# Experts' first layer and values as fp16 products, the second sequence loaded first, the first decays spread by TensorE

## The chip, the cores and the metric

The kernel runs on the 8 cores of one Trainium2 chip, as one program in which every core works on its own two of the 16 sequences; no core waits for another. The metric is the device time of the slowest core, in microseconds. The engines of a core are TensorE (PE, with its weight loads PEld), VectorE (DVE), ScalarE (ACT), GpSimd (POOL) and SyncE (SP), which issues most of the DMAs.

## The reference

The input x is 16 sequences of 512 tokens of 256 features. The reference computes a residual layer of gated delta-rule attention and a residual layer of experts:

```python
q, k, v = silu(conv(x @ w_q)), silu(conv(x @ w_k)), silu(conv(x @ w_v))   # x here: layernorm(x); 16 heads
beta = sigmoid(x @ w_b) * 2.0
g = -exp(A_log) * softplus(x @ w_a + dt_bias)            # the decays
for t in tokens:                                         # per sequence and head
    S = S * exp(g_t)
    S = S + k_t outer ((v_t - k_t @ S) * b_t)
    o_t = (q_t * scale) @ S
x = x + layernorm((rmsnorm(o) * norm_w * silu(x @ w_g)) @ w_out)

V = x @ Wv.T + bv                                        # experts, 8 of them, 2 chosen per token
score = layernorm(V @ Wg.T + bg) + sigmoid(alpha) * layernorm(norm(Wp V) / sqrt(8))
w, sel = softmax of the two best scores
delta = sum over e of w_e * (silu(V @ W1[e].T + b1[e]) @ W2[e].T + b2[e])
x = x + layernorm(V + delta)
```

## The kernel before, in words

The 16 heads of each of a core's two sequences are taken in 8 pairs, so there are 16 items, i = 0 to 15. An item passes through stages: *a*, the projections to q, k and v by fp16 products, the convolution by taps on VectorE and silu; *b*, the decays, the keys and an inverse of 128x128 triangles per chunk by six levels of doubling (`b_M`, `b_V`, `b_U` and their evictions `b_Me`, `b_Ve`, `b_Ue`); *c*, the recurrence over the four chunks, the gate and the output projection. The work is laid out in slots; the stages of an item lie in successive slots, so each slot holds parts of up to four items. A steady slot takes some 30.7 us.

Ahead of the slots stands a first part, in FIRST_ORDER and SLOT_0_ORDER. SP issues x of the first sequence, the constants, the weights, x of the second sequence and more, in one queue. `n_bn` to `n_xT` normalise x and transpose it by TensorE (L592), `n_ab` projects it to z, the inputs of the decays and betas (L616): the first sequence starts the sum in a bank, the second closes it. The `g_` steps turn z into decays: an exponential and a logarithm, a turn by TensorE, running sums by a product with a triangle of ones (L698, L702), then a store of the row sums to memory (`g_scratch`). From there SP loads them back, broadcast over the partitions: `grow` (the sums as rows, L479) and `gam` (sums at the ends of chunks, L486). `b_sel` (POOL, L903) masks grow with a triangle, `b_E0` and `b_E1` (ACT, L910) take the exponentials of four units each, `b_kw` and `b_gam` and what follows scale the keys by them. `warm` steps are products with no use but to keep TensorE busy: L1524, on a bank that nobody reads.

Behind item 15 follow a draining slot and a last slot, in which the experts run in four quarters q (two sequences by two halves of 256 tokens): a layernorm of the attention's output (`x_`, `y_` steps), a turn by TensorE (`y_turn`, L1301) and its copy to f32 (`y_xT`), then `q_mm` for the scores with a square root by a power on POOL (`q_cn`, L1333), the first layer `h_mm` (L1339) and the values `o_V`, both f32 products on that copy, the router (`r_`, `t_` steps), and the second layer and final layernorm (`o_` steps).

What stands when on an engine is set by tables of step names with a lag, written out in full for the first slots, the steady slots, the draining slot and the last one. A function for each stage yields the name of its next step, and `issue_slot` goes through the table and advances the function that waits for that name:

```python
    for name in lag_of:
        if name in pending:
            thread, lag = pending.pop(name)
            park(thread, lag, advance(thread, True))
```

So each engine's queue holds its instructions in the order of the table; an engine takes them strictly in that order and waits at each for its semaphores (`s.need`, `s.done`) and banks.

## Time and profile before

| | us |
|---|---|
| median of three runs | 597.14 |
| lowest and highest | 595.49 and 597.57 |
| the profiled execution | 595.36 |
| its span, slowest core (2) | 594.1 |
| spans of cores 0 to 7 | 587.5, 591.7, 594.1, 590.1, 591.3, 586.6, 589.9, 593.2 |
| TensorE busy on core 2 | 558.8 (94%) |
| VectorE busy | 537.3 (90%) |
| ScalarE busy | 477.6 (80%) |
| GpSimd busy | 342.4 (58%) |

The span is the time from a core's first instruction to its last. A busy TensorE is an engine with an instruction under way; matmuls are pipelined, so its share is not that of its peak. The shares are means over the whole span; the first 95 us and the last 50 look different from the steady slots between them. The granted clock is given as a share of full speed: 1.0 is 2.4 GHz, 0.5 the lower level of 1.2 GHz.

### The profile page before, as it was taken

How to read it: one execution, taken by the hardware profiler on the slowest of the kernel's cores; microseconds unless marked ns; L12 is line 12 of the kernel's file. 1: busy time of each engine (PE TensorE's matmuls, PEld its weight loads, DVE VectorE, ACT ScalarE, POOL GpSimd, SP SyncE). 2: the span in 40 equal slices, each digit the busy share in tenths (PEclk: the TensorE clock that was granted, in tenths of full speed). 3: DMA queues.
4: the chain of work that ended last, by engine and by line, in shares of the span. 5: the costliest groups of instructions: out<-in, count | busy, mean ns of one | idle time of the engine just before them, and what ended most of it. 6: DMA issues, size and time to landing. Idle time of an engine off the chain costs nothing.

```text
span 594.1 us, 18801 instructions; the slowest of 8 cores (586.6 to 594.1 us)
## 1 busy us (share of the span) xinstructions
PE 558.8 (94%) x6071; PEld 459.1 (77%) x6071; DVE 537.3 (90%) x1362; ACT 477.6 (80%) x1463; POOL 342.4 (58%) x503
## 2 busy tenths in 40 slices
PE   4686899999999999999999999999999999999996
PEld 3373678888888888888888888888888888877875
DVE  3477999999999999999999999999999999879898
ACT  3546889998999899898989899889998888864440
POOL 2204583756575656665665667555765564654851
PEclk9898999999999999999999999999999999999998
DMA  7041112030302011010202030203010200000001
GB/s 206 22 123 39 49 68 75 1 87 2 73 15 59 31 57 31 24 65 20 69 6 82 2 87 2 87 2 86 3 51 2 68 2 16 2 3 1 2 0 72
DMA packets 26432, 25.12 MB, mean 42 GB/s; under 512 B 2617, under 2 KB 21570, under 8 KB 26338
## 3 DMA queue, kind: packets, MB, share of 16 engines
q1 hardware_dynamic: 25266, 23.82, 13.6%
q8 instruction: 53, 0.87, 0.6%
q14 instruction: 41, 0.34, 0.2%
q10 hardware_dynamic: 1072, 0.10, 0.1%
HBM read 22.80 MB, written 1.11 MB: 40 GB/s over the span
## 4 chain that ended last, share of the span: by engine, by line
PE 81%; DVE 7%; POOL 3%; issue 3%; ACT 3%; DMA 2%; SPq 0%; DVEq 0%; POOLq 0%; ACTq 0%
PE ps_a L795 13%; PE ps_a L1225 7%; PE ps_b L935 7%; PE ps_a L967 6%; PE cs L1123 5%; PE co L1151 5%; PE b L1048 4%; PE co L1150 4%; PE bu L1085 4%; PE cs L1138 4%; PE cs L1107 4%; PE b L1033 4%; PE co L1198 3%; PE ps_b L951 2%; POOL e_rv L1333 1%
## 5 line engine op out<-in xcount | busy, mean ns | idle before, releaser
L810 DVE SCALAR_TENSOR_TENSOR cv<-ps_a,taps,cv 128x511 f32<-128x511 f32 (+2 forms) x192 | 141.6, 741 | 11.3 <-ACT cv L803 10.5
L1053 ACT CAST tt<-b 128x256 f16<-128x256 f32 x192 | 75.7, 394 | 21.7 <-PE b L1048 21.6
L1217 POOL TENSOR_TENSOR yT_lo<-yT,yT_hi 128x256 f16<-128x256 f32 x64 | 43.3, 677 | 83.5 <-ACT yT_hi L1210 83.5
L1041 DVE TENSOR_TENSOR m<-b,const 128x256 f16<-128x256 f32 x192 | 79.5, 414 | 7.5 <-PE b L1033 6.1
L1090 ACT CAST tt<-bu 128x256 f16<-128x256 f32 x192 | 76.2, 397 | 1.0 <-PE bu L1085 0.7
L803 ACT ACTIVATE cv<-ps_a,taps 128x512 f32<-128x512 f32 x64 | 44.4, 695 | 23.7 <-PE ps_a L795 23.6
L979 DVE SCALAR_TENSOR_TENSOR bat<-ps_a,w,dec 128x256 f32<-128x256 f32 x128 | 53.0, 476 | 3.0 <-DVE w L859 2.6
L1048 PE MATMUL b<-m,tt 128*128 128x64 f16 x768 | 54.1, 193 | 1.7 <-DVE m L1041 1.6
L1033 PE MATMUL b<-tt,bhi 128*128 128x64 f16 x768 | 53.9, 192 | 1.8 <-ACT bhi L1001 1.3
L1085 PE MATMUL bu<-tt,m 128*128 128x64 f16 x768 | 53.8, 192 | 0.5 <-ACT tt L1090 0.4
L995 POOL TENSOR_TENSOR tt<-bat,const 128x512 f16<-128x512 f32 x32 | 37.2, 1162 | 29.2 <-PE b L1071 29.0
L1048 PEld LDWEIGHTS b<-m,tt 128*128 128x128 f16 x768 | 40.8, 98 | 14.7 <-issue 9.6
L1183 POOL TENSOR_TENSOR rms<-rms,minus_half 128x2 f32<-128x2 f32 x64 | 45.0, 703 | 5.0
L1151 PE MATMUL co<-uu,bat 128*128 128x128 f32 x256 | 47.1, 276 | 0.4 <-ACT yT_hi L1210 0.4
L910 ACT ACTIVATE dec<-dec,gate_tok 128x128 f32<-128x128 f32 x128 | 41.2, 402 | 5.8 <-POOL dec L903 5.8
L1085 PEld LDWEIGHTS bu<-tt,m 128*128 128x128 f16 x768 | 40.3, 97 | 6.9 <-issue 0.7
L1033 PEld LDWEIGHTS b<-tt,bhi 128*128 128x128 f16 x768 | 41.3, 97 | 5.2 <-ACT bhi L1001 1.6
L814 ACT ACTIVATE ps_a<-cv 128x512 f32<-128x512 f32 x64 | 39.9, 625 | 3.0 <-DVE cv L810 3.0
L795 PE MATMUL ps_a<-xh,wqkv_hi 128*128 128x512 f16 x128 | 38.5, 382 | 3.4 <-DVE bat L979 3.2
L1192 DVE SCALAR_TENSOR_TENSOR yy<-co,rms,sg 128x128 f32<-128x128 f32 x128 | 38.6, 343 | 2.4 <-POOL rms L1183 1.8
L1151 PEld LDWEIGHTS co<-uu,bat 128*128 128x128 f32 x256 | 38.6, 192 | 2.4 <-issue 0.5
L1175 ACT ACTIVATE sqo<-co 128x128 f16<-128x128 f32 x128 | 35.3, 295 | 4.6 <-PE co L1151 4.6
(296 smaller groups left out, 1835.4 us busy)
## 6 DMA issues: line engine op xcount, KB each, us to landing
grow<-g_scratch SPq DMA_DIRECT2D x32, 256.0 KB, 4.3
wqkv<-in_w_qkv SPq DMA_DIRECT2D x8, 512.0 KB, 5.5
gam<-g_scratch SPq DMA_DIRECT2D x32, 96.0 KB, 2.9
wgate<-in_w_gate SPq DMA_DIRECT2D x8, 256.0 KB, 4.0
wout<-in_w_out SPq DMA_DIRECT2D x8, 256.0 KB, 3.7
x_in<-in_x SPq DMA_DIRECT2D x4, 256.0 KB, 5.5
out_y<-e_hth SPq DMA_DIRECT2D x2, 256.0 KB, 2.5
const<-in_const SPq DMA_DIRECT2D x1, 448.0 KB, 10.9
```

The lines of the kernel that those rows point to most:

```text
L795: ins = pe.matmul(ps[:], w[hp % 2][:, k, j * P:(j + 1) * P], x[b][:, k, :], start=n == 0 and k == 0, stop=n == 2 and k == KT - 1)
L803: s.done(act.activation(y[:], ps[:], ACT.Copy, scale=tap[:, j, TAPS - 1:TAPS]), f"a_cv{j}")
L810: s.done(dve.scalar_tensor_tensor(y[:, r:], ps[:, 0:T - r], tap[:, j, TAPS - 1 - r:TAPS - r], y[:, r:], ALU.mult, ALU.add), f"a_tap{j}{r}")
L979: ins = dve.scalar_tensor_tensor(bat[:, p:p + 2, u, :], ps[:, n * 2 * P:(n + 1) * 2 * P] .rearrange("p (q t) -> p q t", q=2), col(w1[p], u ...
L1033: ins = pe.matmul(half_bank(bank, l)[:, k], bhi[:, u, :], half_of(tt[:, 0], l, 0)[:, u], start=True, stop=True)
L1041: s.done(dve.tensor_tensor(half_of(m1[:, l, units(g), :], l, 0), half_bank(bank, l), half_of(mask[:, l, :].unsqueeze(1).broadcast_to([P, 4 ...
L1048: ins = pe.matmul(half_bank(bank, l)[:, k], tt[:, 1, u, :], half_of(m1[:, l], l, 0)[:, u], start=True, stop=True)
L1053: s.done(act.copy(even, half_bank(bank, l)), f"b_Ve{l}{g}")
L1085: ins = pe.matmul(half_bank(bu, l)[:, k], m1[:, l, u, :], half_of(tt[:, 1], l, 1)[:, u], start=True, stop=True)
L1090: s.done(act.copy(half_of(tt[:, 1, units(g), :], l, 1), half_bank(bu, l)), f"b_Ue{l}{g}")
L1151: ins = pe.matmul(co[:, e], at[:, 2 * m + h, :], uu[:, h, :], start=m == 0, stop=True)
L1183: s.done(pool.tensor_tensor(rms[:, both], rms[:, both], minus_half[:, 0:2], ALU.pow), f"c_p{m}")
```

## The change

The change has four parts.

1. *Loads and the first sequence's order.* Both x are issued ahead of the constants. In FIRST_ORDER the second sequence goes first: `n_turn1` and `n_ab1` open the sum, `n_ab0` closes it; 20 warm-up products stand ahead of the first turn.
2. *First decays.* For units 0 to 3 of item 0 the row sums no longer pass through memory. `g_bc` multiplies a broadcast column of rates with the triangle on TensorE, `g_neg` (ACT) copies the result negated into `dec`, `g_sel` (POOL) masks it, and `b_E0` follows. `b_sel` of item 0 then takes units 4 to 7 alone, from the load as before, and `b_E1` follows that.
3. *Experts.* `h_mm` and `o_V` become three fp16 products each: high by high, low weight by high, high weight by low. In slot 16 `s_w`, `s_v` (ACT) and `s_wl`, `s_vl` (POOL) split the two weights, scaled by 64, into buffers that the last items no longer use; `s_b` scales the biases and the second layer to match. Each quarter gets `y_xh` (ACT) and `y_xl` (POOL) to split its turned input.
4. *Tables.* `b_Tf`, `b_Ve` and `b_T` share one semaphore. All tables but the steady one are written anew; the steady one only takes up the five new steps, which exist in slot 16 alone.

```diff
         load_x(0)
+        load_x(1)
         sp.dma_start(c32[:], a["const32"]).then_inc(s_c32, 16)
...
-        load_x(1)
         load_gate(0)
...
-                    ins = pe.matmul(ps_b[:], wab[:, k, shifted], xT[b][:, k, :], start=b == 0 and k == 0,
-                                    stop=b == 1 and k == KT - 1)
+                    ins = pe.matmul(ps_b[:], wab[:, k, shifted], xT[b][:, k, :], start=b == 1 and k == 0,
+                                    stop=b == 0 and k == KT - 1)
...
+        def split_expert_weights():
+            of_parity = last_of(NP - 2)
+            users = [f"a_proj{j}" for j in range(4)] + ["b_g0", "b_g1"]
+            for name, w, hi, lo in (("s_w", w1x, w1h, w1l), ("s_v", wv, wvh, wvl)):
+                if (yield name):
...
+                    s.need(act, of_parity, *users)
+                    act.activation(hi, w[:], ACT.Copy, scale=W_SCALE)
+                    s.done(act.activation(w[:], w[:], ACT.Copy, scale=W_SCALE), name)
+                if (yield name + "l"):
...
+                    s.done(pool.tensor_tensor(lo, w[:], hi, ALU.subtract), name + "l")
+            if (yield "s_b"):
+                pool.wait_ge(s_late, 16 * N_LATE)
+                pool.tensor_scalar(w2[:], w2[:], W_SCALE, None, ALU.mult)
+                s.done(pool.tensor_scalar(b2v[:], b2v[:], W_SCALE, None, ALU.mult), "s_b")
...
+            if (yield "g_bc"):
+                s.need(pe, 0, "g_spt", "g_max", "g_th")
+                for u in range(4):
+                    ins = pe.matmul(ps_b[:, u * P:(u + 1) * P], by_chunk[:, u // 2, 0, u % 2:u % 2 + 1].broadcast_to([P, P]),
+                                    upper, start=True, stop=True)
+                s.done(ins, "g_bc")
+            if (yield "g_neg"):
+                s.need(act, 0, "g_bc")
+                s.done(act.mul(dec[:, 0:4, :], ps_b[:].rearrange("p (u t) -> p u t", t=P), -1.0), "g_neg")
+            if (yield "g_sel"):
+                s.need(pool, 0, "g_neg")
+                s.done(pool.affine_select(out=dec[:, 0:4, :], in_=dec[:, 0:4, :],
+                                          pattern=[[0, 4], [1, P]], compare_op=ALU.is_ge, fill=NEG, base=0,
+                                          channel_multiplier=-1), "g_sel")
...
+                if i == 0:
+                    yield from exponentials(0, 0, "g_sel")
                 if (yield "b_sel"):
...
-                    s.done(pool.affine_select(out=dec[:], in_=grow[:], pattern=[[0, NU], [1, P]], compare_op=ALU.is_ge,
+                    u = slice(0 if i else 4, NU)
+                    s.done(pool.affine_select(out=dec[:, u, :], in_=grow[:, u, :], pattern=[[0, NU if i else 4], [1, P]],
...
+            if (yield f"y_xh{q}"):
+                s.need(act, last, "a_proj0", "a_proj1", "a_proj2", "a_proj3", "b_g0", "b_g1")
+                turned = at_step["y_turn"][:].rearrange("p (k t) -> p k t", k=KT)
+                s.done(act.copy(xTh, turned), f"y_xh{q}")
+            if (yield f"y_xl{q}"):
+                s.need(pool, 0, f"y_xh{q}")
+                s.need(pool, last, "a_proj0", "a_proj1", "a_proj2", "a_proj3", "b_g0", "b_g1")
+                s.done(pool.tensor_tensor(xTl, xTe[:], xTh, ALU.subtract), f"y_xl{q}")
...
+                s.need(pe, 0, f"y_xl{q}", "s_wl")
                 for m in range(KT):
-                    for k in range(KT):
-                        ins = pe.matmul(at_step["h_mm"][:, m * HT:(m + 1) * HT], w1x[:, k, m * P:(m + 1) * P], xTe[:, k, :],
-                                        start=k == 0, stop=k == KT - 1)
+                    for n, (w, x) in enumerate(((w1h, xTh), (w1l, xTh), (w1h, xTl))):
+                        for k in range(KT):
+                            ins = pe.matmul(at_step["h_mm"][:, m * HT:(m + 1) * HT], w[:, k, m * P:(m + 1) * P], x[:, k, :],
+                                            start=n == 0 and k == 0, stop=n == 2 and k == KT - 1)
```

Three places of the queues follow. SP's queue at the start of the program, before (x_in0 and x_in1 are the two sequences, const32 the f32 constants with the identity for the turns and the ones of the warm-ups, wab the weights of z):

```order
L495 DMA x_in0<-in_x 128x512 x2
L498 DMA const32<-in_const32 128x528
L499 DMA wab<-in_w_ab 128x2x128
L465 DMA wqkv<-in_w_qkv 128x1024
L495 DMA x_in1<-in_x 128x512 x2
L469 DMA wgate<-in_w_gate 128x512
```

and in the changed kernel:

```order
L514 DMA x_in0<-in_x 128x512 x2
L514 DMA x_in1<-in_x 128x512 x2
L518 DMA const32<-in_const32 128x528
L519 DMA wab<-in_w_ab 128x2x128
L484 DMA wqkv<-in_w_qkv 128x1024
L488 DMA wgate<-in_w_gate 128x512
```

The second sequence has moved from behind the projections' weights to the second place, and the constants and all else stand one row later.

ScalarE's queue between slot 0 and slot 1, before (dec are the decays, taken four units at a time, sq the squared keys, wqkv the next weights to be split):

```order
L910 ACTIVATE dec<-dec,gate_tok0 128x128 [waits g_dve,b_sel]
L910 ACTIVATE dec<-dec,gate_tok0 128x128 x3
L842 ACTIVATE sq<-ps_b 128x512 [waits b_kT]
L767 ACTIVATE alpha<-alpha 128x1 [waits expert_weights_in]
L631 ACTIVATE wqkv_hi1<-wqkv 128x2x128 [waits wqkv_in]
L632 ACTIVATE wqkv<-wqkv 128x2x128
L910 ACTIVATE dec<-dec,gate_tok0 128x128 [waits g_dve,b_sel]
L910 ACTIVATE dec<-dec,gate_tok0 128x128 x3
```

and in the changed kernel (g_sel and b_sel are the two selections on GpSimd, gam the sums loaded from memory, cv1 the first tap of slot 1):

```order
L955 ACTIVATE dec<-dec,gate_tok0 128x128 [waits g_dve,g_sel]
L955 ACTIVATE dec<-dec,gate_tok0 128x128 x3
L895 ACTIVATE sq<-ps_b 128x512 [waits b_kT]
L820 ACTIVATE alpha<-alpha 128x1 [waits expert_weights_in]
L977 ACTIVATE gam<-gam 128x384 [waits gam_in1,gam_in0]
L955 ACTIVATE dec<-dec,gate_tok0 128x128 [waits g_dve,b_sel]
L955 ACTIVATE dec<-dec,gate_tok0 128x128 x3
L856 ACTIVATE cv1<-ps_a1,taps 128x512 [waits a_proj3,a_silu1,normw_scaled]
```

The splits of the next weights have moved away from between the two groups of exponentials, and the exponential of gam, with its wait for two loads, has moved in ahead of the second group; the first group waits for the selection of TensorE's result, no longer for the loads.

GpSimd's queue in the last slot, before, from the last but one low part of an attention output (yT_lo) on (e0 to e3 are the quarters, rv the power step of the scores, rstd and var those of layernorms, rms that of the attention's output):

```order
L1217 TENSOR_TENSOR yT_lo<-yT,yT_hi 128x256
L1333 TENSOR_TENSOR e0_rv<-e0_c2,half 128x2x8
L1180 TENSOR_TENSOR rms<-msq,epsq1 128x2
L1183 TENSOR_TENSOR rms<-rms,minus_half 128x2
L1276 TENSOR_TENSOR e2_rstd<-e2_rstd,minus_half 128x2
L1392 TENSOR_TENSOR e0_var<-e0_var,minus_half 128x4
L1217 TENSOR_TENSOR yT_lo<-yT,yT_hi 128x256
L1333 TENSOR_TENSOR e1_rv<-e1_c2,half 128x2x8
L1276 TENSOR_TENSOR e3_rstd<-e3_rstd,minus_half 128x2
L1333 TENSOR_TENSOR e2_rv<-e2_c2,half 128x2x8
```

and in the changed kernel, from the first quarter's power step on (xl0 and xl1 are the low parts of the experts' input):

```order
L1403 TENSOR_TENSOR e0_rv<-e0_c2,half 128x2x8
L1240 TENSOR_TENSOR rms<-msq,epsq1 128x2
L1277 TENSOR_TENSOR yT_lo<-yT,yT_hi 128x256
L1243 TENSOR_TENSOR rms<-rms,minus_half 128x2
L1338 TENSOR_TENSOR e2_rstd<-e2_rstd,minus_half 128x2
L1377 TENSOR_TENSOR xl0<-e1_xT,xh0 128x2x256
L1468 TENSOR_TENSOR e0_var<-e0_var,minus_half 128x4
L1277 TENSOR_TENSOR yT_lo<-yT,yT_hi 128x256
L1377 TENSOR_TENSOR xl1<-dec,xh1 128x2x256
L1403 TENSOR_TENSOR e1_rv<-e1_c2,half 128x2x8
L1338 TENSOR_TENSOR e3_rstd<-e3_rstd,minus_half 128x2
L1403 TENSOR_TENSOR e2_rv<-e2_c2,half 128x2x8
```

The subtractions of the second and the third quarter's low parts now stand ahead of the second quarter's power step, and the third quarter's power step follows one row behind that.

## Rows read from the trace of the kernel before

**Rows 1.** Cores: span, mean granted TensorE clock

```profile
core 2: 594.1 us, clock 0.991
...
core 5: 586.6 us, clock 0.998
```

**Rows 2.** TensorE's timeline, core 2: start, us, engine, line, operation

```profile
95.52 0.60 PE L837 MATMUL ps_b<-const,kq 128*128 128x128 f32 x4
```

**Rows 3.** TensorE's timeline, core 5

```profile
88.16 0.60 PE L837 MATMUL ps_b<-const,kq 128*128 128x128 f32 x4
```

**Rows 4.** Chain of waits, core 2, the start: start us, us, what

```profile
1.17 0.42 SPq L495
...
1.64 6.32 DMA const<-in_const
...
8.10 4.42 PE bu L1524 x20
...
17.06 3.65 PE ps_b L616 x4
20.71 0.89 PE b L592 x8
...
22.41 1.97 PE ps_b L616 x4
...
34.83 6.44 DMA grow<-g_scratch
...
46.98 4.45 PE ps_a L795 x12
```

**Rows 5.** VectorE's timeline, core 2, statistics of x

```profile
14.60 0.75 DVE L559 BATCH_NORM_STATS2 n_stats<-x_in 128x6 f32<-128x256 f32 x2 [2.44 <-DMA x_in<-in_x]
```

**Rows 6.** Chain of waits, core 5, z and the slot 1 projections

```profile
18.45 1.97 PE ps_b L616 x4
...
41.67 1.47 PE ps_a L795 x6
```

**Rows 7.** VectorE's timeline, core 2, first masked copy

```profile
55.01 0.42 DVE L1041 TENSOR_TENSOR m<-b,const 128x256 f16<-128x256 f32 x1
```

**Rows 8.** VectorE's timeline, core 5, taps and first masked copy

```profile
43.96 4.28 DVE L810 SCALAR_TENSOR_TENSOR cv<-ps_a,taps,cv 128x511 f32<-128x511 f32 x6 [0.83 <-ACT cv L803]
48.16 0.41 DVE L1041 TENSOR_TENSOR m<-b,const 128x256 f16<-128x256 f32 x1
```

**Rows 9.** Windows, core 2: stretch, length, busy PE PEld DVE ACT POOL, clock, DMA, GB/s

```profile
55.00:95.50 40.50, 36.86 (x432) 27.93 (x433) 38.38 (x79) 33.82 (x99) 22.07 (x30) 1.00 0.24 69
...
567.00:594.10 27.10, 20.57 (x102) 17.02 (x100) 23.72 (x139) 4.52 (x14) 9.30 (x8) 0.93 0.11 40
```

**Rows 10.** GpSimd's timeline, core 2, tail

```profile
559.26 2.90 POOL L1333 TENSOR_TENSOR e_rv<-e_c,half 128x16 f32<-128x16 f32 x1 [0.55 <-DVE e_score L1405]
```

**Rows 11.** The page, part 2: GB/s in 40 slices

```profile
GB/s 206 22 123 39 49 68 75 1 87 2 73 15 59 31 57 31 24 65 20 69 6 82 2 87 2 87 2 86 3 51 2 68 2 16 2 3 1 2 0 72
```

**Rows 12.** Source L486, core 2, loads of gam at the start

```profile
L486 SPq DMA_DIRECT2D gam<-g_scratch x2: 489/1014/1538, 35.9 to 36.5; - x2
...
DMA to landing us min/median/max: 7.6/7.7/7.8
```

**Rows 13.** ScalarE's timeline, core 2, second exponentials

```profile
45.04 1.26 ACT L910 ACTIVATE dec<-dec,gate_tok 128x128 f32<-128x128 f32 x4
```

**Rows 14.** Groups by form: busy us, mean ns of one

```profile
L1005 POOL TENSOR_TENSOR blo<-bat,bhi 128x512 f16<-128x512 f32 x32 | 37.1, 1161 | 0.9 <-ACT bhi L1001 0.9
...
L1001 ACT CAST bhi<-bat 128x512 f16<-128x512 f32 x32 | 19.8, 620 | 0.1
```

**Rows 15.** TensorE's timeline, core 2, tail

```profile
552.70 1.89 PE L1339 MATMUL b<-e_xT,w1x 128*128 128x256 f32 x8
...
567.25 0.63 PE L1301 MATMUL ps_a<-const,vch 128*128 128x128 f32 x4
```

**Rows 16.** Chain of waits, core 2, an output product

```profile
541.75 0.66 PE ps_a L1225 x6
```

More of the change, by code:

```diff
@@ L896, in queries, with exponentials @@
                     s.done(act.activation(epsq[p][:], ss[:, 1], ACT.Copy, bias=EPS_Q * 4e-6, scale=EPS_Q), "b_eps")
+            def exponentials(g, at, selected):
+                if (yield f"b_E{g}"):
+                    s.need(act, at, selected)
+                    s.need(act, 0, "g_cums")
+                    for u in range(4 * g, 4 * g + 4):
+                        ins = act.activation(dec[:, u, :], dec[:, u, :], ACT.Exp,
+                                             bias=gate_tok[0][:, i * NU + u:i * NU + u + 1])
+                    s.done(ins, f"b_E{g}")
             def decays():
+                if i == 0:
+                    yield from exponentials(0, 0, "g_sel")
                 if (yield "b_sel"):
@@ L1267, in spreads @@
                     s.need(dve, 0, f"{which}_mv{q}")
-                    s.done(dve.tensor_scalar(rstd[:, k, :], mv[:, k, :, 1], LN_EPS * (1.0 if k else ACC_SCALE ** 2), None,
+                    s.done(dve.tensor_scalar(rstd[:, k, :], mv[:, k, :, 1], LN_EPS * (ACC_SCALE, 1.0, W_SCALE)[k] ** 2, None,
                                            ALU.add), f"{which}_ve{q}")
@@ L1347, in value @@
             def value(m):
-                for k in range(KT):
-                    ins = pe.matmul(result(m), xTe[:, k, m * P:(m + 1) * P], wv[:, k, :], start=k == 0 and (apart or m == 0), stop=False)
+                for n, (x, w) in enumerate(((xTh, wvh), (xTh, wvl), (xTl, wvh))):
+                    for k in range(KT):
+                        ins = pe.matmul(result(m), x[:, k, m * P:(m + 1) * P], w[:, k, :],
+                                        start=n == 0 and k == 0 and (apart or m == 0), stop=False)
                 return ins
             if (yield f"o_V{q}"):
+                s.need(pe, 0, f"y_xl{q}", "s_vl")
                 for bank in bank_of["o_V"] if apart else [bank_of["o_V"]]:
@@ L1491, in expert @@
                 s.need(pe, 0, f"w_T{q}")
-                pe.wait_ge(s_late, 16 * N_LATE)
+                s.need(pe, 0, "s_b")
                 for m in range(HC):
```

151 lines of the change are left out of this document (88 added, 63 removed).

## The prediction

> **What bounds the kernel now.** I read the spans of all cores first. The slowest, core 2, spans 594.1 us, the fastest, core 5, 586.6 us [rows 1]. Then I looked for where these 7.5 us arise: the first transpose of the keys (L837) of the fourth slot stands at 95.52 us on core 2 and at 88.16 us on core 5 [rows 2, 3]. From there to the end both need the same, 498.6 and 498.4 us. So which core is the slowest, and by how much, is settled in the first 95 us; what follows costs the same on both.
>
> The chain of waits of the start shows what settles it [rows 4]. TensorE waits for the constants until 8.1 us and runs 20 warm-up products in 4.42 us at the lower clock level (0.22 us each). The first z projection (the inputs of the decays and betas, L616) takes 3.65 us, the second 1.97 us, at the upper level; the second starts late because the second sequence came late: its second half is awaited until 14.6 us [rows 5]. z is complete at 24.4 us. Then come the decays: their store and the broadcast load (6.44 us) stand in the chain, and behind them slot 1's projections, twelve products in 4.45 us, at the lower level again. On core 5 z is complete at 20.4 us, and six of these products take 1.47 us, at the upper level [rows 6]. My measure for slot 1 is the vector engine's first masked copy (L1041), for behind it both cores run alike: 55.0 us on core 2, 48.2 us on core 5, and from it to the transpose of the fourth slot 40.5 and 40.0 us [rows 2, 3, 7, 8].
>
> In the last stretch the vector engine is busy for 23.72 of 27.1 us [rows 9], and GpSimd's power steps (L1333, 2.9 us each) hold up the chain before it [rows 10].
>
> **The change part by part.** All times are core 2's in the profiled execution, which took 595.36 us with a span of 594.1 us, 1.3 us around it. The median of the runs shown is 597.14 us, 1.8 us above.
>
> *Second x ahead of the constants.* The constants now stand behind 512 KB more in the same queue, and TensorE begins with them. They were issued at 1.64 us and took 6.32 us [rows 4]; two more issues of x at 0.42 us [rows 4] go ahead, 0.9 us with the gaps, so if nothing else changed they would land at 8.9 us. The other bound is that the 512 KB pass first: from 8.0 us on, 2.6 us at the 206 GB/s of the first slice [rows 11], so 10.6 us. I take 9.8 us, the middle, since neither row shows which of the two holds.
> The Trainium skill (DMA: Bandwidth & Descriptors, Queues, rings and completion order) says that on each DMA engine descriptors are consumed in the order of their ring; by that rule alone the constants land at the late end, 10.6 us, and the whole sum would be 0.8 us worse. The trace agrees in so far as the second x, issued behind the weights, is the last of these to be waited for [rows 5].
> From the constants on TensorE runs 20 warm-ups (4.4), eight transposes (0.9), five warm-ups (0.5 at half the lower level's 0.22 us), eight transposes (0.9) and two projections (3.9), with some 0.4 us for a copy that these don't cover: 11.0 us, with the upper level reached behind the warm-ups. The second x is no longer late: its own chain, 6.1 us from 14.6 to its transposes at 20.71 us [rows 4, 5], ends at 14.1 us if it lands at 8.0, when the warm-ups end at 14.2. So z is complete at 20.8 us (19.9 to 21.6) against 24.4 on core 2 and 20.4 on core 5. If both projections ran at the lower level, 3.65 each, it would be 24.2.
>
> *First decays by TensorE.* Added: four f32 products of 128 columns (1.0 us, a quarter of the 3.94 us for four of 512; below, the 0.60 us of four transposes [rows 2]), a negation on ScalarE and a selection on GpSimd, some 0.6 us each. The first four exponentials no longer wait for the load, so slot 1's projections start while TensorE is still warm. But the other half still goes through memory, and GpSimd's scaling of the keys (kend) needs both halves; the vector engine's ktok and its taps stand behind that. And the row sums now come later: TensorE puts k_turn and the four new products ahead of them (1.5 us, less four warm-ups), ScalarE the fp16 copies of the second x (1.2, two at 0.62 [rows 14]) and the negation (0.6). I count 1.2 us later to the store.
> ScalarE now also has the exponential of gam ahead of the second half of the decays. Those transfers were issued at 35.9 and 36.5 us and took 7.6 to 7.8 us [rows 12], so they land at 44.1 us, 2.8 us behind the decays' own. Before, nobody waited for them then: the second exponentials ran from 45.04 to 46.3 us [rows 13], 21.9 us after z. Now: 19.7 us from z to the landing of gam (44.1 less 24.4), 1.2 later, 0.5 for gam's 384 columns (by the 0.62 us of 512), 1.3 for the exponentials: they end 22.7 us after z. Nothing is won in this link, 0.8 us are lost.
> Behind it there is a gain. Before, 8.7 us passed from there to the masked copy (46.3 to 55.0), since the projections ran at the lower level. Now they are done: ktok as one more pass of a tap's length, and six taps of 0.71 us [rows 8], 5.0 us. The 12 gate products ahead of the inverse lose up to 1.5 us if TensorE has cooled down (12 in 4.45 us, or twice 1.47 [rows 4, 6]), of which the taps hide 0.4: 6.1. I take 5.5. Masked copy at 20.8 + 22.7 + 5.5 = 49.0 us; with the late constants and the lower level 50.4. Core 5 gains little on its 48.2. The slowest of eight cores will stand near the late end: 50.4 against 55.0, a gain of 4.6 us. The orders of slots 1 and 2 are rewritten; the vector engine idles 2.1 us of the 40.5 behind the masked copy [rows 9], so they can give between -1.5 and +1.5 us, and I take 0.
>
> *Splits in slot 16.* Four ScalarE copies of 128x512 at 0.62 us, two GpSimd subtractions at 1.16 us [rows 14] and two scalings, at most the same. They stand where the splits of the next weights and the first lag's work are missing in this slot: 0.2 us; 2.5 if TensorE waits for all of ScalarE's; below, 0.
>
> *Experts' products.* Four f32 products of h_mm for a quarter take 1.89 us (L1339 [rows 15]); twelve fp16 ones are two groups of six at 0.66 [rows 16], so 1.32. Eight groups, four of h_mm and four of o_V, save at most 4.6 us of TensorE. None of it lies on the chain of waits, which at the end runs over GpSimd and the vector engine. Added for each quarter: one ScalarE copy (0.6) and one GpSimd subtraction (1.16). Two of the four subtractions stand in GpSimd's queue ahead of the power steps that held up the chain, at 559.26 us and the one behind it [rows 10]. That is 2.3 us, of which 0.55 falls into GpSimd's idle time ahead of 559.26; earlier starts meet 0.2. So the turn of the fourth quarter (567.25 us [rows 15]), behind these power steps, comes 1.5 us later. Behind it the vector engine has five small router steps less (by its 139 instructions in 23.72 us, 0.17 each, 0.8 us [rows 9]), TensorE up to 1.1 us less: net 0.0 to +0.8, taken as +0.3; bounds -1 (TensorE's saving there counts in full) and +3 (all four subtractions count, less 1.6).
> The Trainium skill (Perfetto Trace Analysis, Identifying the Most-Contended Engine) holds that the matmuls' busy share is a bad measure of how near TensorE is to its limit, and weight loads a better one. In the last stretch these are busy for 17.02 of 27.1 us against 20.57 for the matmuls [rows 9]: by this rule TensorE has room there, which speaks against the change, and the 4.6 us are worth nothing; by the matmuls' share a good part would count.
>
> Sum: -4.6 (start) + 0.2 (slot 16) + 0.3 (end) = -4.1 us. On the profiled execution 591.3 us; on the median 597.14 - 4.1 = 593.0 us.
>
> **Rivals.**
> 1. The start gives little: the constants land late, and slot 1 hangs on gam as above. Late z (21.6), 24 us to the exponentials (a store and a gam slower by 1.3), 6.1 behind: 51.7, and 1.5 us lost by the new orders: 53.2 against 55.0. Total 597.14 - 1.8 + 0.5 = 595.8 us. For it speaks that gam lands behind the decays; against it that the projections' 4.45 us shrink in any case.
> 2. GpSimd's queue takes the end: +3 instead of +0.3, 595.7 us. Against it: the first and the fourth subtraction meet idle time.
> 3. TensorE was the bound of the end: 3.3 of its 4.6 us come back, less 1.0 lost to GpSimd: 597.14 - 4.6 + 0.2 - 2.3 = 590.4 us. With the 1.5 us of the new orders as well, 588.9. For it: the matmuls' 20.57 of 27.1 us; against it the vector engine's 23.72.
> 4. Slower: TensorE stays at the lower level through both z projections, as in one on core 2. The place is the stretch between the warm-ups and z; the price 3.4 us there and, since the warm-ups did not hold, the same level in the projections (3, twelve in 4.45) and gate products of slot 1. With the late constants z ends at 25.0, masked copy at 25.0 + 22.7 + 3 + 6.1 = 56.8, +1.8; with GpSimd's +3 at the end 597.14 + 4.8 = 601.9 us. It decides when the clock is down at z on any one core, since the slowest counts.
> 5. The change does not do what it says: x lands early and is not used, because TensorE starts with the constants. On the fast cores that is part of the forecast (20.8 against 20.4); if the slow cores also keep their 24.4, it gives rival 1's time.
>
> **How the numbers follow.** Forecast 0.50, rivals 1 and 5 together 0.18, rival 2 0.09, rival 3 0.15, rival 4 0.08. 0.5% is 3.0 us, about what a measurement of this kernel can tell from no change. Faster by more than that is below 594.2 us: rival 3 and four fifths of the forecast, 0.56. Slower is above 600.1: 0.08. The same: 0.36. The range holds the forecast's own bounds (590.5 to 596), rivals 1 and 2 and the inner part of rival 3, and 2 us beyond for the unshown waits: 588.8 to 597.8 us.
>
> **What would show it.** In the profile of the changed kernel: the constants' landing and the end of the second z projection (20 to 21.6 us on all cores); the first exponentials before the decays' load has landed; gam's exponential right ahead of the second exponentials, with a wait on gam's transfer; slot 1's six products at 1.3 to 1.5 us; the fourth slot's L837 transpose near 91 us on the slowest core; from there to the end 498 to 499.5 us. The forecast is wrong if that last stretch changes by more than 2 us, or if the spread of the cores' spans stays at 7 us.

## The result, and the profile after

The changed kernel took 604.02 us (median of five; one disturbed run is left out of the comparison, the others took 603.04 to 604.93) against 597.57 us (595.49 to 597.66): slower by the ratio 1.0122, interval 1.0098 to 1.0145, where 593.0 us was forecast. The profiled execution took 604.93 us.

The spans of the fastest and the slowest core, to be held against [rows 1]:

```profile
core 0: 595.5 us, clock 0.993
...
core 3: 603.6 us, clock 0.980
```

The spread stayed, at 8 us: one of the two signs that the prediction had named for being wrong. But the fourth slot's transpose of the keys, now L890, stands earlier than in [rows 2]; TensorE's timeline, on the slowest core:

```profile
92.81 0.63 PE L890 MATMUL ps_b<-const,kq 128*128 128x128 f32 x4
```

From there to the end core 3 needs 510.8 us, where 498.6 were needed before: the other sign. The start has won 2.7 us, and what lies behind it has lost 12.2. To find the place I took one more mark from TensorE's timeline, the keys' transpose of slot 16, and the four turns of the experts' input (L1363); here on core 0, the fastest:

```profile
486.21 0.66 PE L890 MATMUL ps_b<-const,kq 128*128 128x128 f32 x4
...
539.25 0.66 PE L1363 MATMUL b<-const,e_xf 128*128 128x128 f32 x4
...
549.46 0.66 PE L1363 MATMUL b<-const,e_xf 128*128 128x128 f32 x4 [0.15 <-DVE e_xf L1355]
...
556.81 0.63 PE L1363 MATMUL ps_a<-const,dec 128*128 128x128 f32 x4 [1.01 <-DVE acc L1294]
...
567.61 0.66 PE L1363 MATMUL ps_a<-const,vch 128*128 128x128 f32 x4 [2.57 <-DVE vch L1355]
```

From the fourth slot to slot 16 it took 398.8 us here and 399.0 on core 2 before: the change did nothing to the steady slots. Single cores do lose time there (core 4 of the changed kernel took 401.2 us, core 4 of e7 below 403.2, core 7 before the change 399.6), so which core is the slowest is not wholly settled by the start. The same marks of the kernels with another end give one table that carries most of what follows. A stretch reads alike on all cores to 0.1 us up to the fourth turn (but for one core of e6, with 49.1 in the first column) and to 0.5 us behind it, except where a core's clock went down.

| kernel, core | slot 16 to first turn | to second | to third | to fourth | to the end | slot 16 to end |
|---|---|---|---|---|---|---|
| before, 2 | 48.5 | 7.7 | 7.0 | 9.6 | 26.9 | 99.6 |
| changed, 0 | 53.0 | 10.2 | 7.4 | 10.8 | 27.9 | 109.3 |
| changed, 3 | 54.7 | 10.2 | 7.3 | 10.8 | 29.2 | 112.2 |
| e1 start alone, 0 | 48.6 | 7.7 | 7.0 | 9.6 | 26.9 | 99.7 |
| e2 end alone, 1 | 53.0 | 10.2 | 7.3 | 10.8 | 28.0 | 109.3 |
| e3 splits behind, 0 | 52.9 | 10.2 | 7.4 | 10.8 | 28.3 | 109.6 |
| e4 new orders, f32, 1 | 49.0 | 9.4 | 7.0 | 11.1 | 27.0 | 103.5 |
| e5 fp16, old orders, 0 | 52.6 | 8.1 | 8.8 | 11.9 | 28.1 | 109.4 |
| e6 hidden splits, 0 | 48.6 | 8.1 | 8.8 | 11.3 | 27.9 | 104.7 |
| e9 no low part, 0 | 48.6 | 7.7 | 7.0 | 9.4 | 27.2 | 99.9 |
| e10 low part on DVE, 0 | 48.6 | 9.2 | 7.3 | 10.4 | 28.5 | 104.0 |
| e13 changed, no low part, 0 | 53.0 | 9.5 | 6.5 | 10.8 | 28.9 | 108.6 |

GpSimd's timeline in slot 16 of the changed kernel, core 0, shows the first loss (L673 and L676, L677 are the split and the scaling, L1049 the triangular selection of the decayed products, on which TensorE's inverse waits):

```profile
493.20 1.16 POOL L673 TENSOR_TENSOR wgate_lo<-w1x,wgate_hi 128x512 f16<-128x512 f32 x1
...
494.46 0.63 POOL L1049 TENSOR_SCALAR_AFFINE_SELECT bat<-bat 128x512 f32<-128x512 f32 x1
...
507.87 1.51 POOL L676 TENSOR_SCALAR w<-w 128x512 f32<-128x512 f32 x1
509.36 0.86 POOL L677 TENSOR_SCALAR b2v<-b2v 128x256 f32<-128x256 f32 x1
...
510.33 0.63 POOL L1049 TENSOR_SCALAR_AFFINE_SELECT bat<-bat 128x512 f32<-128x512 f32 x1
```

The second selection comes 24.1 us behind the mark of slot 16. With the start alone (e1, core 0, mark at 490.25) it comes 19.9 us behind it:

```profile
510.17 0.63 POOL L1010 TENSOR_SCALAR_AFFINE_SELECT bat<-bat 128x512 f32<-128x512 f32 x1
```

In the changed kernel TensorE then stands still (core 0 again):

```profile
509.62 0.61 PE L1011 MATMUL ps_b<-const,vch 128*128 128x128 f32 x4
512.02 0.28 PE L1108 MATMUL b<-m,tt 128*128 128x64 f16 x4 [1.80 <-ACT tt L1150]
```

On core 3 the same pause is followed by gate products, and some products just ahead of them, at the lower level: a pair of gate products takes 0.63 us where core 0 has 0.38. That is the 1.7 us between the two cores in the first column. The windows of core 3 (columns as in [rows 9], slot 16's end, draining slot, last slot in two) show the clock that goes with it, 0.94 and 0.82 where the last stretch had 0.93 before:

```profile
506.50:519.70 13.20, 11.13 (x133) 9.82 (x130) 9.32 (x23) 8.06 (x27) 8.84 (x12) 0.94 0.01 2
519.70:546.10 26.40, 23.26 (x259) 19.64 (x257) 18.26 (x58) 16.30 (x56) 11.29 (x17) 0.96 0.01 2
546.10:574.40 28.30, 22.89 (x171) 18.84 (x170) 25.84 (x110) 13.64 (x42) 21.66 (x22) 0.94 0.00 1
574.40:603.60 29.20, 22.67 (x108) 18.36 (x108) 24.77 (x133) 4.84 (x14) 10.76 (x9) 0.82 0.10 37
```

The start is in the chain of waits of core 3, against [rows 4]:

```profile
2.57 9.62 DMA const<-in_const
...
12.32 4.33 PE bu L1600 x20
...
18.95 3.45 PE ps_b L635 x8
...
35.69 8.21 DMA gam<-g_scratch
...
48.67 2.56 PE ps_b L995 x12
...
51.48 0.43 DVE m L1101
```

z ends at 22.4 us, ScalarE waits 5.65 us for gam, the gate products run at the lower level (2.56 us for 12), and the first masked copy comes at 51.5 us (46.1 on the fastest core), against 55.0 and 48.2 in [rows 7, 8].

### The profile page after: what moved, and what is told of

The parts are those of the page before. It is cut to its first block, busy times and chain, and to the rows that moved or that the text cites. A ratio compares the mean times of both kernels' runs of the same rounds, so it can differ in the third digit from the quotient of the medians.

```text
span 603.6 us, 18947 instructions; the slowest of 8 cores (595.5 to 603.6 us)
## 1 busy us (share of the span) xinstructions
PE 561.2 (93%) x6111; PEld 461.9 (77%) x6111; DVE 542.6 (90%) x1362; ACT 482.1 (80%) x1472; POOL 351.2 (58%) x512
## 4 chain that ended last, share of the span: by engine, by line
PE 80%; DVE 8%; issue 3%; DMA 3%; POOL 2%; ACT 2%; SPq 1%; DVEq 0%; ACTq 0%; POOLq 0%
PE ps_a L848 12%; PE ps_b L995 7%; PE ps_a L1285 6%; PE ps_a L1027 5%; PE cs L1183 5%; PE co L1211 4%; PE b L1108 4%; PE co L1210 4%; PE bu L1145 4%; PE b L1093 4%; PE cs L1198 4%; PE cs L1167 4%; PE co L1258 2%; PE ps_b L1011 2%; DMA const<-in_const 2%
## 5 line engine op out<-in xcount | busy, mean ns | idle before, releaser
L1101 DVE TENSOR_TENSOR m<-b,const 128x256 f16<-128x256 f32 x192 | 79.5, 415 | 12.8 <-PE b L1093 11.1
L1055 POOL TENSOR_TENSOR tt<-bat,const 128x512 f16<-128x512 f32 x32 | 37.2, 1161 | 28.2 <-PE b L1131 28.0
L1108 PEld LDWEIGHTS b<-m,tt 128*128 128x128 f16 x768 | 40.9, 98 | 15.6 <-issue 11.9
L1210 PE MATMUL co<-state,kqs 128*128 128x128 f32 x192 | 38.7, 283 | 1.2 <-ACT yT_hi L1270 1.0
```

Source lines behind the costliest of these rows:

```text
L1101: s.done(dve.tensor_tensor(half_of(m1[:, l, units(g), :], l, 0), half_bank(bank, l), half_of(mask[:, l, :].unsqueeze(1).broadcast_to([P, 4 ...
L1108: ins = pe.matmul(half_bank(bank, l)[:, k], tt[:, 1, u, :], half_of(m1[:, l], l, 0)[:, u], start=True, stop=True)
L1210: pe.matmul(co[:, e], kqs[p][:, q_in, m - 1, :], state[:, h, :], start=True, stop=False)
```

## The experiments

All times are medians, and ratios stand against the kernel before in runs on the same chip. It took 595.7 to 597.0 us there.

**e1 and e2: the two halves.** e1 is the changed start alone, e2 everything else alone.

```diff
 # e1: as the changed kernel, but of before:
-    SLOT_ORDER, DRAIN_ORDER, LAST_ORDER, expert() and split_expert_weights() of the change
 # e2: as the changed kernel, but of before:
-    load_x(1) early, FIRST_ORDER, SLOT_0_ORDER to SLOT_2_ORDER, g_bc, g_neg, g_sel and exponentials()
```

> The changed start alone (second x early, first decays by TensorE, the new orders of the first part and of slots 0 to 2); experts as f32 products, slot 16 and the two last slots in the order of before. If start and end are independent: the fourth slot's transpose of keys stands near 92.8 us on the slowest core as in the changed kernel (95.5 before) and the end is as before, 498.6 us behind it, so 594.5 us (593.5 to 595.5) against some 597.5. If instead the start only shifts work that is then missing in the later slots: no gain, 597 us or more.

> The other half alone: fp16 products of the experts, splits in slot 16, new orders of the two last slots, start as before. If the loss lies wholly behind the transpose of keys of slot 16 (112.0 us to the end in the changed kernel, 99.4 before): 597.5 + 12 = 609.5 us (607 to 611). If the loss came out of the start's new order carried along, it would be 600 us or less.

e1 took 593.18 us, 0.9945 (0.9924 to 0.9967), e2 607.17 us, 1.0186 (1.0164 to 1.0208): by the ratios -3.3 and +11.1 us, together 7.8, where the whole change lost 7.3: the same within these intervals. The halves do not touch each other; the loss lies wholly behind slot 16's mark (109.3 us there in e2, 99.7 in e1).

**e3: GpSimd's steps moved within slot 16.**

```diff
-    ... b_R0.2 s_wl b_Ve21.2 ... c_yl3.3 s_b c_S0.2 ... c_S1.2
+    ... b_diag0.1 s_wl b_U21.2 ... c_yl3.3 c_S0.2 ... c_S1.2 s_b
```

> The changed kernel with two steps of GpSimd moved within slot 16: the subtraction for the first layer's weights goes behind the first triangular selection, the scaling of second layer and biases to the slot's end. Theory A (GpSimd's queue in slot 16 holds TensorE up ahead of both selections, and TensorE then runs at the lower clock level for a while): slot 16 gives back some 3.5 to 4 of its 4.8 us, so 600.2 us (599.5 to 601). Rival (ScalarE's four copies are what holds slot 16 up): at most 1 us back, 603 us.

605.51 us, 1.0145 (1.0116 to 1.0173): nothing came back. Slot 16 itself did gain 2.2 us on core 0: the second selection comes 21.8 us behind the mark (at 491.33), 2.4 earlier than in the changed kernel and still 1.8 later than in e1, and TensorE's work behind it 2.2 earlier. Moving the subtraction gained nothing: the selection ahead of which it had stood came 1.1 us earlier, but GpSimd's next step (L1055) starts 10.5 us behind the mark in both kernels. And the scaling, 2.4 us, now stood ahead of the steps that scale an attention output, and TensorE waited there instead. GpSimd's timeline, and TensorE's below it:

```profile
513.09 0.63 POOL L1049 TENSOR_SCALAR_AFFINE_SELECT bat<-bat 128x512 f32<-128x512 f32 x1
...
521.06 1.50 POOL L676 TENSOR_SCALAR w<-w 128x512 f32<-128x512 f32 x1
522.54 0.86 POOL L677 TENSOR_SCALAR b2v<-b2v 128x256 f32<-128x256 f32 x1
523.37 0.19 POOL L1240 TENSOR_TENSOR rms<-msq,epsq 128x2 f32<-128x2 f32 x1
```

```profile
525.06 0.44 PE L1258 MATMUL co<-const,yy 128*128 128x128 f32 x2 [1.91 <-DVE yy L1252]
```

So theory A fell in this form: it names the engine of one part of the loss, 2.2 us, but the wait moved along with the step, to where the path crossed that queue next; and 1.8 us of slot 16's loss have to do with neither of the two steps.

**e4: the new orders of the two last slots without fp16.**

```diff
 # start, DRAIN_ORDER and LAST_ORDER of the change; expert() and SLOT_ORDER of before
-    ... y_xT0 x_x1 y_bn1 y_mv1 y_ve1 y_xh0 c_u2.3 ... y_xl0 ...
+    ... y_xT0 x_x1 y_bn1 y_mv1 y_ve1 c_u2.3 ...
```

> The changed start and the new orders of the two last slots, but experts as f32 products, without splits and without the two new steps for each quarter. Theory B (the new orders of the two last slots cost the time there, 7.8 us): 604 less the 4.8 us of slot 16, 599 us (598 to 600.5). Theory C (the fp16 products with their copies and subtractions cost it, and the orders are harmless): as the start alone, 594.5 us (593.5 to 596).

597.87 us, 1.0021 (1.0004 to 1.0038). Theory B, only in part: the orders cost 3.9 us behind slot 16's mark (103.5 against 99.6), not 7.8, and there is no fp16 in them. (Five cores lie at 103.5 to 103.7, with a last stretch at clock 0.94 to 0.99; the other three, at 0.90 and 0.91, at 104.9.) Where it starts can be read from TensorE's timeline: the last product group of item 15's inverse (`b_F`, first half) stands 35.4 us behind slot 16's mark in e1 (at 490.25) and 38.2 us behind it in e4 (at 486.71).

```profile
525.64 0.23 PE L1091 MATMUL b<-tt,r 128*128 128x128 f16 x1
...
528.96 0.71 PE L1144 MATMUL cs<-vtok,tinv 128*128 128x128 f32 x4 [0.42 <-ACT tinv L1098]
```

And in e4:

```profile
524.90 0.22 PE L1106 MATMUL b<-tt,r 128*128 128x128 f16 x1
...
526.69 0.71 PE L1159 MATMUL cs<-vtok,tinv 128*128 128x128 f32 x4 [0.25 <-ACT tinv L1113]
```

The recurrence of that item, which needs the inverse (L1144 in e1, L1159 in e4), starts later by 1.3 us, and its last slot's part by 1.5 to 2.

**e5 and e6: fp16 in the old orders; the splits in idle time.** In e6 the splits stand in the draining slot and the scaling at the one place of slot 16 where GpSimd is idle for 2.44 us.

```diff
 # e5: DRAIN_ORDER and LAST_ORDER of before, and for each quarter q
-    y_xT0
+    y_xT0 y_xh0 y_xl0
 # e6: as e5, and in SLOT_ORDER and DRAIN_ORDER
-    s_w, s_wl, s_v, s_vl, s_b in slot 16
+    b_t21.1 s_b                                               (slot 16)
+    b_Ue21.2 s_w ... c_u3.3 s_wl ... b_T0.2 s_v ... c_u0.2 s_vl   (draining slot)
```

> The whole change, but the two last slots in the order of before, with each quarter's fp16 copy and subtraction right behind its f32 copy. From the transpose of keys of slot 16 to the end: 99.6 us with the changed start alone, 103.5 with the new orders and f32 products, 109.3 to 112 with the whole change. If the new orders are to blame for 4.0 us by themselves: 99.6 + 4.1 (slot 16) + 1.8 (copies and subtractions) = 105.5, total 599 us (598 to 600). Rival: the new orders were needed to make room for the copies and subtractions, and the old ones do worse with them: 603 us or more.

> As the kernel above, but the splits of the two weights moved into the draining slot and the scaling of biases and second layer on GpSimd to the end of slot 16, each into a stretch in which its engine stands idle in the trace of the changed start alone (ScalarE 1.6 and 0.9 us, GpSimd 2.28, 2.28 and 2.44 us). Theory (the 4.1 us of slot 16 are a matter of place, since the splits have no one waiting for them until the last slot): 599 - 4 = 595 us (593.5 to 596). Rival (the 2.5 us of ScalarE and 4.7 us of GpSimd delay what follows wherever they stand): 597.5 us or more. If the fp16 products were worth their TensorE time: below 593.2.

e5 took 604.69 us, 1.0132 (1.0097 to 1.0166): the rival. Old orders with fp16 are as slow as new ones. e6 took 599.72 us, 1.0052 (1.0031 to 1.0074). Its first column is 48.6 us again: all 4.0 us of the splits (e5's 52.6 less 48.6) were a matter of their place. The total missed its forecast, since 5.0 us stay lost behind the first turn.

**e9 and e10: the subtraction.**

```diff
 # e9, on e6: y_xl left out, and in both products
-    (w1h, xTh), (w1l, xTh), (w1h, xTl)
+    (w1h, xTh), (w1l, xTh), (w1h, xTh)
 # e10, on e6: y_xl on the vector engine
-                s.done(pool.tensor_tensor(xTl, xTe[:], xTh, ALU.subtract), f"y_xl{q}")
+                s.done(dve.tensor_tensor(xTl, xTe[:], xTh, ALU.subtract), f"y_xl{q}")
```

> The kernel with hidden splits (599.7), without the subtraction for the low part of the experts' input; the third of the three products takes the high part once more, so TensorE has the same work. Left out is the correction by the low part of that input. Theory G (the four subtractions, 1.16 us each, in GpSimd's queue ahead of its power steps and ahead of the first layer cost most of the 5.1 us that the last slot lost with the fp16 products): 599.7 - 3.5 = 596.2 us (595 to 597). Theory T (the products and ScalarE's copies cost it, with TensorE at the lower clock level for part of the end): 599 us or more.

> The kernel with hidden splits (599.7), the four subtractions on the vector engine in place of GpSimd, at the same place of the order. Theory G: GpSimd's power steps start earlier; the vector engine takes some 0.5 us for each: 597.5 us (596.5 to 598.5). Rival: the vector engine has no room in the last slot either (23.72 of 27.1 us before), and the subtraction only changes its queue: 599.5 us or more.

e9 leaves out the correction by the low part of the input, so it gives a price and is no kernel to keep; its first layer waits for ScalarE's copy instead of the subtraction. It took 592.72 us, 0.9959 (0.9946 to 0.9972): more came back than theory G had expected, 4.8 us behind slot 16's mark on core 0 (104.7 to 99.9). In that is the lower clock that followed the waits in e6, between the third and the fourth turn 0.71 to 0.92 on the eight cores, where e9 had 1.00 on core 0; core 5 needed 106.9 us in e6, 100.0 in e9. e10 took 596.62 us, 1.0019 (1.0004 to 1.0035), a third of the way by the ratios; the vector engine's subtraction took 0.69 us, not 0.5. GpSimd's timeline of e6 shows that a subtraction costs more than its 1.16 us: at the head of the queue it first waits for ScalarE's copy (1.10 and 1.19 us), and the power step (L1389) behind it waits too.

```profile
547.43 1.16 POOL L1363 TENSOR_TENSOR xl<-e_xT,xh 128x512 f16<-128x512 f32 x1 [1.10 <-ACT xh L1359]
548.54 2.90 POOL L1389 TENSOR_TENSOR e_rv<-e_c,half 128x16 f32<-128x16 f32 x1
...
556.64 1.15 POOL L1363 TENSOR_TENSOR xl<-dec,xh 128x512 f16<-128x512 f32 x1 [1.19 <-ACT xh L1359]
557.75 2.90 POOL L1389 TENSOR_TENSOR e_rv<-e_c,half 128x16 f32<-128x16 f32 x1
```

The same two power steps in e9, against first turns at 539.72 (e9) and 537.49 us (e6):

```profile
548.36 3.08 POOL L1385 TENSOR_TENSOR e_rv<-e_c,half 128x16 f32<-128x16 f32 x1
...
555.99 2.90 POOL L1385 TENSOR_TENSOR e_rv<-e_c,half 128x16 f32<-128x16 f32 x1 [0.55 <-DVE e_score L1463]
```

Behind the first turn they start at 8.6 and 16.3 us in e9, at 11.1 and 20.3 us in e6: 2.4 and 4.0 us for two and three subtractions.

**e13: the subtraction inside the changed kernel.**

```diff
 # on the changed kernel, the edit of e9
```

> The changed kernel without the four subtractions for the low part of the experts' input; the third product takes the high part once more. Left out is the correction by that low part. Orders, splits in slot 16 and ScalarE's copies are those of the change. If the new orders of the two last slots cost their 3.9 us here too, as they did with f32 products: 593.2 + 4.1 (slot 16) + 3.9 = 601.2 us (600 to 602). If in the changed kernel it is the subtraction that costs the last slots their time, and the orders only give it room: 593.2 + 4.1 = 597.3 us (596.5 to 599).

603.43 us, 1.0121 (1.0084 to 1.0158): the first expectation, exceeded by 1.4 us. In the new orders leaving out the subtraction wins only 0.7 us behind slot 16's mark (109.3 to 108.6 on core 0), in the old ones 4.8. But the clock blurs the 0.7. The windows from the first turn on (columns as in [rows 9]), of the changed kernel's core 0, then of e13's core 0 and core 6:

```profile
539.25:567.61 28.36, 21.23 (x171) 17.78 (x171) 25.90 (x110) 13.55 (x42) 21.68 (x22) 1.00 0.00 1
567.61:595.50 27.89, 21.41 (x108) 17.00 (x108) 24.56 (x133) 4.74 (x14) 10.77 (x9) 0.92 0.11 39
```

```profile
543.95:570.64 26.69, 21.25 (x171) 17.80 (x170) 23.50 (x110) 13.43 (x42) 18.65 (x19) 1.00 0.00 1
570.64:599.50 28.86, 22.31 (x108) 18.25 (x108) 23.77 (x133) 4.84 (x14) 9.63 (x8) 0.87 0.10 37
```

```profile
571.89:599.10 27.21, 19.77 (x108) 16.11 (x108) 23.58 (x133) 4.74 (x14) 9.65 (x8) 0.93 0.11 39
```

Up to the fourth turn 1.7 us come back. The last stretch is 0.7 us shorter where the clock stayed (core 6, 0.93 against 0.92) and 1.0 longer on core 0, at 0.87. So at the same clock the subtraction costs some 2.3 us in the new orders, and on seven of e13's eight cores, with a last stretch at 0.86 to 0.87, a large part of that goes to the lower clock. Without it the new orders cost 4.7 us on core 0 (108.6, less slot 16's 4.0, against e9's 99.9) and some 3 at the same clock (core 6's last stretch in the place of core 0's); with f32 products they cost 3.9.

**e7 and e8: the start in two parts.**

```diff
 # e7, on e1: second x early, all decays through memory
-    ... g_bc g_neg k_cp g_sel ... b_E0 warm12 warm13 b_sel warm14
+    ... k_cp ... warm12 warm13 b_sel b_E0 warm14
 # e8, on e1: second x late and FIRST_ORDER of before, first decays by TensorE
-        load_x(1)                      (ahead of the constants)
+        load_x(1)                      (behind the projections' weights)
```

> Of the changed start only the early second x with the orders of the first part and of slots 0 to 2; all eight units of the first decays pass through memory as before; the rest of the program as before. If the early x makes the gain of the start (593.2 against 596.6 for the start as a whole): 593 to 594.5 us, and the first exponentials still do not matter, since the keys' scaling needs the second half anyway. If TensorE's decays make it: 596 us or more.

> Of the changed start only the first decays by TensorE with the orders of slots 0 to 2; the second x is loaded where it was, and the first part is in the order of before; the rest as before. z ends near 24.4 us on the slowest core as before. If the early x makes the gain: 596 to 597.5 us. If TensorE's decays make it by starting slot 1's projections while TensorE is warm (4.45 us down to 1.5 to 2.6): 593.5 to 595 us.

596.62 us, 0.9995 (0.9980 to 1.0010), and 596.10 us, 0.9988 (0.9963 to 1.0013): neither half gains, both together 3.3 us. Each leaves one of two late things. The fourth slot's transpose of the keys, as a mean over the eight cores of the profiled execution, says the same: 92.1 us before, 93.2 in e7, 92.0 in e8, 90.6 in e1. In e7 z is early (21.8 us on core 7), but TensorE has nothing to do until the decays come back (it idles 7.4 us), and slot 1's projections run at the lower level; core 7's chain of waits:

```profile
45.34 5.27 PE ps_a L795 x12
```

In e8 they run at the upper level, but z ends at 24.1 us on core 3, and ScalarE waits for gam:

```profile
45.43 0.52 ACT L938 ACTIVATE gam<-gam 128x384 f32<-128x384 f32 x1 [5.31 <-DMA gam<-g_scratch]
```

**e11 and e12: gam out of the way.**

```diff
 # e11, on e1, in SLOT_1_ORDER
-    a_proj3.1 b_gam.1 b_w1.1 b_E1.1 ... a_cv2.1
+    a_proj3.1 b_w1.1 b_E1.1 ... a_cv2.1 b_gam.1
 # e12, on e11
-        load_qkv(1)
         load_gam(0)
+        load_qkv(1)
```

> The changed start alone (593.2) with one step of slot 1 moved on ScalarE: the exponential of gam goes behind the second exponentials and the second first tap, since ScalarE stood idle for 3.6 to 5.7 us for gam's load in the changed kernel. If that wait lies on the path to the first masked copy: the second exponentials start with the decays' own load, 2 to 3 us earlier, and 590.5 us (589.5 to 591.5). If other waits (the keys' scaling, the projections and taps of slot 1) end as late: 593 us.

> As the kernel above, and gam's two loads issued ahead of the 512 KB of the next projections' weights. If the moved exponential has already taken gam off the path: the same time within 0.5 us. If gam's landing still holds up what uses it (the scaled queries of slot 1): up to 1 us faster. If the later weights hold up the splits of slot 1: slower by up to 1 us.

e11 took 590.29 us, 0.9921 (0.9903 to 0.9938), e12 589.71 us, 0.9904 (0.9886 to 0.9921), both faster than the kernel before and the changed one. Whether e12 is better than e11 these intervals don't tell; between e1 and e11 lie 2.9 us by the medians and 1.4 by the ratios to the kernel before, whose intervals overlap; the marks below tell them apart. In e11 the second exponentials start without gam, and the first masked copy comes at 44.8 to 47.3 us on the eight cores, where e1 had 46.2 to 51.8, and the transpose of the fourth slot at 87.1 us in the mean, where e1 had 90.6. ScalarE's timeline, core 2:

```profile
40.68 1.28 ACT L916 ACTIVATE dec<-dec,gate_tok 128x128 f32<-128x128 f32 x4 [2.60 <-POOL dec L928]
43.98 0.51 ACT L938 ACTIVATE gam<-gam 128x384 f32<-128x384 f32 x1
```

**e14 and e15: the place of the constants**, on e12.

```diff
 # e14                                    # e15
+        sp.dma_start(c32[:], ...)         load_x(0)
         load_x(0)                        +sp.dma_start(c32[:], ...)
         load_x(1)                         load_x(1)
-        sp.dma_start(c32[:], ...)        -sp.dma_start(c32[:], ...)
```

> The fastest kernel so far (start of the change, gam's exponential behind and its load early: 589.7) with the f32 constants issued ahead of both sequences. In the changed kernel they landed at 9.7 to 12.2 us, and TensorE waited for nothing else. If the constants set the start: they land near 7 us, z ends 2 us earlier and 588 us (587 to 589). If x then takes the place of the constants as what TensorE waits for (its own chain takes some 6 us from its landing to the turns), and TensorE cools down meanwhile: 590 to 593 us.

> As the kernel above, with the constants between the two sequences, as before the change. If both ends of that trade cost the same: 589.7 us as with both sequences ahead; if the second sequence, which the first part now takes first, lands too late: 590.5 us or more; if the constants alone matter: 588.5 us.

592.48 us, 0.9941 (0.9921 to 0.9962), and 592.31 us, 0.9945 (0.9925 to 0.9964): over 2 us slower than e12 each, by the ratios. With the constants first TensorE waits for the normalised x, and turns it at the lower level, eight turns in 1.97 us where the changed kernel's core 3 took 0.87 (e14, core 3):

```profile
16.52 1.97 PE L592 MATMUL b<-const,vtok 128*128 128x128 f32 x8 [8.88 <-ACT vtok L580]
```

In e15, with the second sequence issued last, core 0 turns it in 1.97 us too, behind a wait of 4.08. What is issued last of the three lands last in these executions. In the chain of waits of e14's core 3:

```profile
2.57 9.54 DMA x_in<-in_x
```

That is the time to 0.1 us that the constants took in the changed kernel, from the same place in the queue.

## Why the prediction was wrong

The start gained, by less than forecast; two other terms of the sum failed. The +0.2 us for the splits in slot 16 measured 4.0 to 5.7, and the +0.3 for the end measured 5.7 to 6.9, above all because the new orders of the two last slots had no term at all.

**The start: right in mechanism, 1.3 us too large.** Forecast -4.6 us, measured -3.3 (e1). The constants were forecast to land at 9.8 us, at most at 10.6; they landed at 9.7 to 12.2. What had been reasoned for that late end holds, though: what stands ahead in the queue lands ahead (e14). The Trainium skill (DMA: Bandwidth & Descriptors, Queues, rings and completion order) puts that as descriptors being consumed in the order of their ring on each DMA engine; e14 agrees, where the last transfer in the queue landed at 12.1 us. Taking the middle between both bounds was one error; the late bound itself, from the mean rate of a slice of 14.9 us, was 1.6 us too early for core 3. From the constants to the end of z it took 10.2 us on core 3 (11.0 forecast). That z to the second exponentials would lose rather than gain was right: 23.3 us to their end on core 3 (22.7), with 5.65 us of waiting for gam, and e11 won by moving that one step. From there to the masked copy 5.8 us (5.5), with the gate products at the lower level as priced. The masked copy was forecast at 50.4 us on the slowest core and came at 51.5; on e1's slowest at 51.8.

**The splits in slot 16: the step that failed first.** Forecast 0.2 us, with 2.5 us for the case that TensorE waits for all of ScalarE; measured 4.0 us, and 5.7 us on cores whose clock then fell. The reason given, that the work of the next weights and of the first lag is missing there, holds for the slot and not for the places: GpSimd's scaling and ScalarE's copies stood ahead of something that TensorE waited for. The scaling cost 2.2 us (e3). The other 1.8 stayed in e3, where ScalarE's four copies stand as before, and one of them (L669) is a step of the chain of waits of the changed kernel's core 3; that they are ScalarE's is read from this chain, as e6 moved the copies and the subtractions together:

```profile
502.16 0.62 ACT wv L669
502.78 0.34 ACT yT L1269
...
503.39 0.60 ACT tinv L1137
```

The prediction had no wait priced for GpSimd, though its idle time in the slot was in the trace. e6 shows that the forecast's 0.2 was to be had, by other places.

**The end: the second step that failed.** Forecast +0.3 us, bounds -1 and +3; measured 5.7 us from the first turn on and in the draining slot (109.3 - 99.6 - 4.0), up to 6.9 where the clock fell. One term was missing and one too small. The rewritten orders of the last two slots were taken to cost nothing, and no sentence of the prediction priced them; alone they cost 3.9 us (e4). And a subtraction was counted at its own 1.16 us, of which little was to remain; the four cost some 2.3 us in the new orders (e13, at the same clock), and 4.8 in the old ones, where they also bring their wait for ScalarE to the head of GpSimd's queue (e6, e9). Rival 2 named GpSimd's queue and the right sign; its +3 is near the price of the subtractions, but short of the end's 5.7, as it had no term for the orders either.

**TensorE's saving: right that it is worth nothing, too large in size.** A group of fp16 products takes 1.31 us from start to start in e9, as forecast; a group of f32 products takes 1.73 in e1, less than the 1.89 of its record, so eight groups save some 3.4 us (an estimate from these two), not 4.6. e9 has the fp16 products and no subtraction, and from slot 16's mark on it is as long as with f32 products (99.9 against 99.7 us). From the first to the fourth turn (columns as in [rows 9]), e1, then e9, core 0:

```profile
538.80:563.05 24.25, 22.44 (x139) 18.86 (x138) 21.98 (x103) 11.35 (x35) 18.25 (x18) 1.00 0.01 1
```

```profile
539.72:563.80 24.08, 20.04 (x163) 16.86 (x161) 21.82 (x101) 12.71 (x38) 18.25 (x18) 1.00 0.01 1
```

TensorE is busy for 2.4 us less, and the stretch is 0.2 us shorter. That is net of ScalarE's four added copies, which no run took out alone. The Trainium skill (Perfetto Trace Analysis, Identifying the Most-Contended Engine) has the matmuls' busy share as a bad measure of how near TensorE is to its limit; these two stretches agree, with TensorE busy for 22.44 of 24.25 us and yet not the limit. Rival 3, with 3.3 us coming back, falls.

**Rival 4,** the only slower one, was wrong in its place: both projections of z together took 3.45 us on core 3, at the upper level, and by TensorE's timeline no core of the profiled execution took more than 3.67, where one of them alone took 3.65 before [rows 4]. Slower came from slot 16 and the end.

What stays open: which of the moved steps of the two last slots makes the 3.9 us of the new orders. The late inverse is read from the trace, and no run moved it alone.

## What to carry to other kernels

Work that nobody waits for is free only where it fits into a gap of its engine's queue, or where what stands behind it in that queue is not waited for either; price it as its duration plus its own wait, at the place where it stands, and look who is behind. A rewritten order is an edit with a price of its own: time it apart from the arithmetic it comes with. Before a small difference in a last stretch is put down to an edit, look at the granted clock of that stretch. Two fixes of one path may be worth nothing each and 3.3 us together, so take both, and then the next wait (here gam's), before judging either.

## What the runs showed of the hardware

GpSimd's scaling of 128x512 f32 by a number, to f32, took 1.50 us, longer than its subtraction of two tiles of that shape, to fp16, 1.16 us, and than its triangular selection on one such tile, 0.63 us; the vector engine did that subtraction in 0.69 us (e10), ScalarE its copy in 0.62. A pause of 1.8 us of TensorE in slot 16 of the changed kernel was followed on cores 1, 2, 3 and 5 by gate products at the lower level and on the other four not, with the same instructions: core 3 took 0.63 us for a pair that core 0 did in 0.38.
